# A graph network's residual layers on one core: setup moved into the engine orders, the reciprocal root on ScalarE, the last normalisation on GpSimd

**Profiler page.** How to read it: one execution, slowest core, us unless ns; L and a number is a source line. 1 busy time by engine, 2 the same in 40 slices (tenths; PEclk the granted TensorE clock), 3 DMA queues, 4 the chain that set the end, 5 groups by cost and what they waited for, 6 DMA issues and landing times.

```text
span 1899.1 us, 26425 instructions
## 1 busy us (share of the span) xinstructions
PE 1677.9 (88%) x7089; PEld 925.7 (49%) x7089; DVE 1672.7 (88%) x5939; ACT 1602.0 (84%) x3137; POOL 1101.8 (58%) x1088
## 2 busy tenths in 40 slices
PE   0889998999999988998899889989999999999983
PEld 0444554445545445554455455556655544444442
DVE  2999999999999988998898888987999889999972
ACT  0468888888888877998898889988999999999992
POOL 0117778333333346875786677577888874555543
PEclk9999999999999988999999999997999999999996
DMA  7101111111111164445668676564663221111100
GB/s 220 33 33 47 43 35 46 35 53 40 41 47 35 46 152 157 125 126 100 118 119 118 97 118 126 101 103 91 114 111 93 86 83 53 43 41 43 36 22 16
DMA packets 144447, 149.22 MB, mean 79 GB/s; under 512 B 47620, under 2 KB 104562, under 8 KB 144044
## 3 DMA queue, kind: packets, MB, share of 16 engines
q1 hardware_dynamic: 116972, 104.69, 18.3%
q0 software_dynamic: 25744, 42.19, 15.8%
q10 hardware_dynamic: 1584, 0.66, 0.1%
HBM read 92.06 MB, written 55.85 MB: 78 GB/s over the span
## 4 chain that ended last, share of the span: by engine, by line
DVE 25%; POOL 21%; PE 19%; ACT 16%; issue 9%; DMA 6%; SPq 2%; POOLq 0%; ACTq 0%; DVEq 0%
PE bank L923 7%; POOL G L677 7%; DVE EL L1220 4%; ACT EL L769 4%; POOL masks L662 4%; DVE EL L1223 3%; ACT S L777 3%; ACT EL L762 3%; DVE EL L1213 2%; POOL row_buf L667 2%; PE bank L911 2%; ACT EL L760 2%; POOL rs L691 2%; POOL rs L685 2%; DVE X L1124 2%
## 5 line engine op out<-in xcount | busy, mean ns | idle before, releaser
L923 PE MATMUL bank<-EL,wT 128*128 128x512 f32 x1476 | 790.8, 633 | 52.3 <-DVE EL L1223 31.8
L769 ACT ACTIVATE EL<-EL 128x512 f32<-128x512 f32 x984 | 592.3, 630 | 38.8 <-DVE EL L1213 31.7
L760 ACT ACTIVATE EL<-bank,cols 128x512 f32<-128x512 f32 x492 | 328.9, 682 | 47.2 <-PE bank L923 25.8
L923 PEld LDWEIGHTS bank<-EL,wT 128*128 128x128 f32 x1476 | 237.0, 191 | 265.7 <-issue 123.6
L762 ACT ACTIVATE EL<-bank 128x512 f32<-128x512 f32 x492 | 288.3, 592 | 77.2 <-PE bank L923 57.3
L677 POOL DMA_INDIRECT G<-totals,meta x300 | 300.8, 1003 | 84.8 <-issue 81.3
L1223 DVE SCALAR_TENSOR_TENSOR EL<-EL,bank 128x512 f32<-128x512 f32 x492 | 330.5, 676 | 17.6 <-ACT EL L769 15.3
L1220 DVE SCALAR_TENSOR_TENSOR EL<-bank,cols,EL 128x512 f32<-128x512 f32 x369 | 270.6, 741 | 32.6 <-ACT EL L769 31.3
L691 POOL TENSOR_TENSOR rs<-ve,minus_half 128x4 f32<-128x4 f32 x123 | 132.1, 1074 | 205.1 <-DVE ve L1197 203.2
L685 POOL TENSOR_TENSOR rs<-ve,minus_half 128x4 f32<-128x4 f32 x123 | 134.7, 1096 | 189.7 <-DVE ve L1173 187.6
L1213 DVE TENSOR_SCALAR EL<-EL 128x512 f32<-128x512 f32 x492 | 208.4, 431 | 30.2 <-ACT EL L760 27.8
(11 more groups left out here) (177 smaller groups left out, 2633.1 us busy)
## 6 DMA issues: line engine op xcount, KB each, us to landing
X<-in_x SPq DMA_DIRECT2D x98, 256.0 KB, 2.7
out<-S SPq DMA_DIRECT2D x98, 256.0 KB, 2.3
totals<-G SPq DMA_DIRECT2D x75, 256.0 KB, 3.3
G<-sorted_src SPq DMA_DIRECT2D x1, 6400.0 KB, 20.0
row_buf<-sorted_src SPq DMA_DIRECT2D x25, 256.0 KB, 3.4
X<-totals SPq DMA_DIRECT2D x25, 256.0 KB, 2.8
row_buf<-in_src SPq DMA_DIRECT2D x1, 6250.0 KB, 19.5
G<-totals,meta POOLq DMA_INDIRECT x300, 4.3
```

The lines of the kernel that those rows point to most:

```text
L760: act.activation(EL[c], bank[:, site_bank(arg, k), :], ACT.Exp, bias=cols[:, SITE_COL[k]:SITE_COL[k] + 1]).then_inc(act_done[c], 1)
L769: act.activation(EL[c], EL[c], ACT.Ln, bias=1.0).then_inc(act_done[c], 1)
L923: pe.matmul(bank[:, to, :], wT[:, w_at, :], EL[c], start=False, stop=True, skip_group_check=True).then_inc(pe_done[c], 1)
```

**Timings so far.**

- time, median of 3 runs: 1909.99 us (1904.56 to 1911.23)
- profiled execution, its time / its span: 1900.94 us / 1899.1 us
- PE (TensorE) busy: 1677.9 us, 88%
- DVE (VectorE) busy: 1672.7 us, 88%
- ACT (ScalarE) busy: 1602.0 us, 84%
- POOL (GpSimd) busy: 1101.8 us, 58%
- granted TensorE clock, mean: 0.972
- L685, L691, L716: GpSimd powers, 128x4, 271 of them: 134.7 + 132.1 + 28.4 us
- L677, L701, L650, L662, L672, L667: gathers and scatters issued by GpSimd: 300.8 + 103.2 + 101.2 + 99.3 + 99.0 + 98.4 us

**Computes.**

```python
x = layernorm(x + lightgcn(x, edge_weight, src, dst, 3))   # three hops of weighted segment sums, summed with x
s = softplus(x)
u = softplus(s @ Wi.T + bi)
msg = softplus(s[dst] @ Wj.T + bj) * (edge_attr @ Wg.T)
u = u + segment_sum(msg, src)
for k in range(3):
    h = softplus(softplus(u) @ W1[k].T + b1[k])
    u = u + h @ W2[k].T + b2[k]
out = layernorm(x + gate * s + softplus(u) @ Wv.T + bv)
```

**Patch.** Setup: the loads, the bias split and the index columns become tasks that the planner places in the engine orders; the attributes are loaded in 25 pieces; each engine's order begins on its own (the planner counts with the times in BEGIN), and the waits for biases sit at their first users. The transposed weights go through banks 4 to 7, so that banks 0 to 3 are open to the orders. Reciprocal root: ScalarE takes the logarithm of variance plus epsilon and then exp(-0.5 x), two 128x4 operations, in place of VectorE's add and GpSimd's power; this holds for both normalisations and for the messages. Last normalisation: four operations on GpSimd with two scalars each, straight from mean and reciprocal root, so the shift operation falls away; the messages' own normalisation stays on ScalarE. The planner's spans, lags and priorities are changed too, and so are the orders that it makes.

```diff
-        HOP, PATIENCE = 0.06, 0.05
+        HOP, PATIENCE = 0.06, 0.01
+        BEGIN = {"sp": 0.7, "pool": 3.0, "act": 12.5, "pe": 11.0, "dve": 3.8}
...
-            sp.dma_start(payload[:, 0:FULLT, 4:PW], attr[0:FULLT * P].rearrange("(t p) f -> p t f", p=P)).then_inc(attr_loaded, 16)
...
-            sp.wait_ge(bias_parts, 1)
-            for part in range(3):
-                sp.dma_start(bias3[part:part + 1, :, :], bpart[:, part, :, :]).then_inc(bias_ready, 16)
...
+                elif op == "payload in":
+                    first, end = arg * TPG, min(arg * TPG + TPG, FULLT)
+                    sp.dma_start(payload[:, first:end, 4:PW], attr[first * P:end * P].rearrange("(t p) f -> p t f", p=P)).then_inc(attr_loaded, 16)
...
+                elif op == "bias rows":
+                    sp.wait_ge(bias_parts, 1)
+                    for part in range(3):
+                        sp.dma_start(bias3[part:part + 1, :, :], bpart[:, part, :, :]).then_inc(bias_ready, 16)
...
+        task("sp", "columns", None, "columns", 3)
+        task("sp", "rows", None, "rows", 4)
+        task("sp", "rows wide", None, "rows wide", 8)
+        task("dve", "gate", None, "gate", 0, ("sp", "columns", None))
+        task("dve", "split", None, "split", 0, ("sp", "columns", None))
+        task("sp", "bias rows", None, "bias rows", 0, ("dve", "split", None))
...
+        for g in range(EG):
+            task("sp", "payload in", g, "payload in", PAYLOAD_DUE + g * PAYLOAD_LAG)
...
-
-            pe.wait_ge(idx_ready, 1)
-            pe.wait_ge(bias_ready, 48)
...
+                        if arg < CHAINS:
+                            pe.wait_ge(bias_ready, 48)
...
-                    pool.tensor_tensor(rs[c][:, 0, :], ve[c][:, 0, :], minus_half[:], ALU.pow).then_inc(pool_front[c], 1)
...
+                if op == "norm":
+                    of, use, c = of_group(arg)
+                    Yc = y_of(use, c, of)
+                    pool.wait_ge(act_tail[c], after(ACT_TAIL, use, "rstd 2"))
+                    for j in range(TPG):
+                        last = pool.tensor_scalar(Yc[:, tile(j)], Yc[:, tile(j)], mv[c][:, 1, j, 0:1], rs[c][:, 1, j:j + 1], ALU.subtract, ALU.mult)
+                    last.then_inc(normed[c], 1)
...
+                    act.activation(rs[c][:, 1, :], mv[c][:, 1, :, 1], ACT.Ln, bias=eps[:, 1:2]).then_inc(act_tail[c], 1)
...
+                    act.activation(rs[c][:, 1, :], rs[c][:, 1, :], ACT.Exp, scale=-0.5).then_inc(act_tail[c], 1)
...
-                    dve.tensor_scalar(ve[c][:, 0, :], mv[c][:, 0, :, 1], EPS / 4, None, ALU.add).then_inc(dve_front[c], 1)
...
-                    dve.tensor_scalar(ve[c][:, 1, :], mv[c][:, 1, :, 1], EPS, None, ALU.add).then_inc(dve_tail[c], 1)
```

More of the change, by code:

```diff
@@ L166, in gnn_kernel @@
         mv = [sb(f"mv{c}", [P, 2, TPG, 2]) for c in range(CHAINS)]
-        ve = [sb(f"ve{c}", [P, 2, TPG]) for c in range(CHAINS)]
-        shift = [ve[c][:, 1, :] for c in range(CHAINS)]
+        shift = [sb(f"shift{c}", [P, TPG])[:] for c in range(CHAINS)]
         rs = [sb(f"rs{c}", [P, 2, TPG]) for c in range(CHAINS)]
-        minus_half = sb("minus_half", [P, TPG])
+        eps = sb("eps", [P, 2])
         iotas, consts = sem("iotas"), sem("consts")
@@ L201, in gnn_kernel @@
         ms = {k: sem(f"msg_{k}") for k in
-              ("v", "stats", "mean", "var", "rstd", "turn", "x1", "xT", "exp_s", "s", "lin", "exp", "log", "sp",
+              ("v", "stats", "mean", "log var", "rstd", "turn", "x1", "xT", "exp_s", "s", "lin", "exp", "log", "sp",
                "attrT", "attr_copied", "g", "msg", "ends", "ends_taken")}
-        act_done, dve_done, pe_done, pool_done = ([sem(f"{e}_done{c}") for c in range(CHAINS)] for e in ("act", "dve", "pe", "pool"))
-        dve_front, pool_front = ([sem(f"{e}_front{c}") for c in range(CHAINS)] for e in ("dve", "pool"))
+        act_done, dve_done, pe_done = ([sem(f"{e}_done{c}") for c in range(CHAINS)] for e in ("act", "dve", "pe"))
+        dve_front, act_front = ([sem(f"{e}_front{c}") for c in range(CHAINS)] for e in ("dve", "act"))
+        act_tail = [sem(f"act_tail{c}") for c in range(CHAINS)]
         dve_tail, turned, normed = ([sem(f"{e}{c}") for c in range(CHAINS)] for e in ("dve_tail", "turned", "normed"))
@@ L260, in gnn_kernel @@
-                "ln": (0.53, 0.63), "copy": (0.50, 0.60), "small": (0.25, 0.35), "tiles act": (1.37, 1.48), "four": (0.44, 0.83), "lin": (0.86, 1.07),
+                "attr": (0.06, 2.5), "source rows": (0.06, 3.5), "first rows": (0.06, 2.5), "table out": (0.06, 3.5), "gather": (1.28, 4.3),
+                "tiny": (0.07, 0.20), "stats": (0.77, 0.86), "mean": (0.26, 0.35), "turn": (0.08, 0.16), "tiles": (1.03, 1.12),
+                "add": (0.60, 0.68), "max": (0.597, 0.68), "max bias": (0.66, 0.745), "cap": (0.335, 0.42), "exp": (0.478, 0.597), "exp bias": (0.57, 0.685),
@@ L261, in gnn_kernel @@
+                "ln": (0.522, 0.63), "copy": (0.466, 0.58), "small": (0.25, 0.35), "tiles act": (1.54, 1.64), "tiles pool": (1.20, 1.35), "four": (0.44, 0.83), "lin": (0.86, 1.07),
                 "lin bias": (1.375, 1.58), "y": (2.30, 2.53), "products": (0.89, 1.12), "products bias": (1.40, 1.63), "hot four": (1.57, 1.65),
-                "count": (0.96, 1.24), "scan": (2.2, 2.3), "offsets": (0.5, 0.7), "table": (3.5, 3.6), "hot one": (0.39, 0.47), "hot rows": (1.35, 1.42),
-                "cum": (0.24, 0.52), "place": (0.86, 1.03), "rank": (0.78, 0.86), "pos": (0.3, 0.4), "near": (2.4, 2.5)}
@@ L264, in gnn_kernel @@
-        GROUP_LAG, STEP_LAG = 9.1, 0.77
+                "count": (0.88, 1.2), "scan": (2.2, 2.3), "offsets": (0.5, 0.7), "table": (3.5, 3.6), "hot one": (0.39, 0.47), "hot rows": (1.21, 1.29),
+                "cum": (0.22, 0.5), "place": (0.86, 1.03), "rank": (0.62, 0.70), "pos": (0.3, 0.4), "near": (2.4, 2.5), "copy four": (1.01, 1.13),
+                "bit": (0.06, 0.165), "columns": (5.9, 7.9), "rows": (3.2, 5.5), "rows wide": (0.4, 20.0), "payload in": (1.2, 4.0), "gate": (0.9, 1.0),
+                "split": (2.6, 2.7), "bias rows": (1.9, 3.8), "ints": (0.9, 1.0), "turn five": (1.2, 1.5), "columns out": (1.2, 1.3), "payload": (0.5, 0.6)}
@@ L265, in gnn_kernel @@
+        GROUP_LAG, STEP_LAG = 9.5, 0.83
+        TAIL_SET, TAIL_LAG = 6, 9.1
         tasks, free_banks = {}, []
@@ L304, in node_tasks @@
                     z = ("dve", ("max", 0), i)
-                step("act", ("exp", k), "exp" + bias(k), z)
+                step("act", ("exp", k), "exp" + bias(k), z, ("dve", "gate", None) if k in CAPPED and i < CHAINS else None)
                 if k in CAPPED:
@@ L311, in node_tasks @@
                     to_u = STEPS[k][0] != U
-                    step("pe", ("lin", k), "lin" if to_u else "lin bias", ("dve", ("max", k), i), takes=None if to_u else (i, k + 1))
+                    step("pe", ("lin", k), "lin" if to_u else "lin bias", ("dve", ("max", k), i),
+                         ("sp", "bias rows", None) if i < CHAINS and not to_u else None, takes=None if to_u else (i, k + 1))
             step("pe", "y", "y", ("dve", LAST, i), takes=(i, "y"))
-            step("dve", "add", "add", ("pe", "y", i), old("dve", "var 2", i), frees=(i, "y"))
+            step("dve", "add", "add", ("pe", "y", i), old("act", "log 2", i), frees=(i, "y"))
             step("dve", "stats 2", "stats", ("dve", "add", i))
[L316 to L320, removed]
+            norm = norm_at(i)
+            was = (norm_at(i - CHAINS), "norm", i - CHAINS) if use else None
+            step("dve", "mean 2", "mean", ("dve", "stats 2", i), was)
+            step("act", "log 2", "tiny", ("dve", "mean 2", i), was)
+            step("act", "rstd 2", "tiny", ("act", "log 2", i))
             if norm == "act":
-                step("dve", "turn", "turn", ("pool", "rstd 2", i))
+                step("dve", "turn", "turn", ("act", "rstd 2", i))
                 step("act", "norm", "tiles act", ("dve", "turn", i))
             else:
-                step("dve", "norm", "tiles", ("pool", "rstd 2", i))
+                step(norm, "norm", "tiles pool" if norm == "pool" else "tiles", ("act", "rstd 2", i))
             if of == "node":
@@ L365, in rank_tasks @@
             for g in range(EG):
-                task("dve", "count hot", g, "hot four", g * HOT_LAG, ("dve", "count hot", g - 1) if g else None, ("pe", "count", g - 2) if g > 1 else None)
+                task("dve", "count hot", g, "hot four", g * HOT_LAG, ("dve", "count hot", g - 1) if g else ("dve", "columns out", None), ("pe", "count", g - 2) if g > 1 else None)
                 task("pe", "count", g, "count", g * HOT_LAG, ("dve", "count hot", g), ("pe", "count", g - 1) if g else None)
@@ L372, in rank_tasks @@
             task("pe", "base", None, "lin", EARLY, ("dve", "table", None))
-            move_tasks("ptr", None, ("sp", "table", None))
+            move_tasks("ptr", None, ("sp", "table", None), ("dve", "payload", None))
             for g in range(EG):
```

(136 more changed lines are left out.)

132 lines of the change are left out of this document (38 added, 94 removed).

**Outcome.** The edit cost 0.63% of the run time.

The changed kernel takes 1920.33 us (median of nine runs, 1915.35 to 1924.67); the kernel before took 1906.89 us in the same series (nine runs, 1901.62 to 1912.31). The ratio is 1.0063, with a 95% interval of 1.0043 to 1.0083: slower by 0.6%, where 3.5% faster had been forecast.

A forecast was written before the change was run, and what follows sets the result against it. The prediction took the SyncE queue to bound the start and nearly full engines (VectorE early, ScalarE and TensorE late) the rest; 28 + 16 + 10 + 12 = 66 us off 1910 us gave 1844 us, range 1795 to 1890 us.

The forecast's parts named there:

- The step that failed: the price of GpSimd's operations: Last normalisation on GpSimd: four two-scalar operations per group at perhaps 0.25 to 0.35 us each, so GpSimd is relieved.
- The start: Kernel start: waits moved to their users let orders begin at about 13 us, not 47.10; 28 us counted as gained.
- The relief of VectorE and ScalarE: Group work after the start: VectorE's relief gives 16 us, ScalarE's 10 in the late stretch, stretches between another 12.
- The rival that was named: SBUF: GpSimd's wide operations stall VectorE, some 130 us more work, ending near 1950 us; chance of slower 0.07.

**Why the prediction was wrong.**

**The main cause.** The four GpSimd operations of the last normalisation take 3.55 us per group, and the planner that fixes every engine's order counted 1.20 us. Nothing else had to be changed to turn the result: with 3.40 us in that one constant, the same instructions took 1838 us in place of 1920 us (0.9623 of the kernel before, interval 0.9567 to 0.9678), and with 2.30 us, half-way, they took 1868 us. GpSimd was busy for 1241 us with either the wrong or the right price. With the wrong one, normalisations came later than the other orders had them: GpSimd makes up 35% of the chain that ended last, against 22% with 2.30 us and 14% with 3.40 us. That the delay went on through SyncE's queue, where stores waited 675 us for normalisations against 272 us and loads of later groups stood behind them, is read from the traces and not shown by a run of its own.

**The step that failed: the price of GpSimd's operations.** The prediction took 0.25 to 0.35 us for a 128x128 operation with two scalars, from a 128x128 iota of 0.237 us, and concluded that GpSimd is relieved, as it loses two powers of 1.08 us per group. The trace has 0.89 us on average and 0.782 us at the least, also with VectorE idle. GpSimd's work grew by 139 us to 1241 us. The Trainium skill, "GPSIMD Engine Reference", section "Elementwise — side-by-side cycle accounting", states about 1.8 cycles per element at 1.2 GHz as the best case of a tight loop on GpSimd. An estimate from it for 128 elements is 0.19 us; this trace's 0.782 us is four times that, so the trace does not bear the figure out as the price of a whole operation. The row that would have priced it right was not in the profile of before: an iota reads no tile and no scalars.

**The step that was missing: what a wrong price does to a fixed order.** The prediction added up what each engine gains or loses, as if orders arranged themselves. The 1.20 us stood in the kernel's own table of spans and agreed with the guess, so it was not questioned. When the 41st group's first normalisation ended, the changed kernel was 21 us ahead of the one before; at the 91st it was 37 us behind.

**The start: gained early, gone at the end.** The forecast was 28 us, with TensorE's orders beginning at about 13 us in place of 47.1. They began early as forecast: the first group's transposes ran from 18.6 us, against 57.1 us before. Then TensorE stood for 15.1 us, because a load of X took 20.1 us behind the broadcast of 6250 KB; the first linear layer came at 34.9 us in place of 59.2, and VectorE did 13 us more work in the first 47.5 us than before (23.0 against 9.8 us). With the root and the last normalisation left as before, the new setup and lags took 1909.9 us against 1910.5 us: the lead of 21 us at the 41st group was down to 3 us at the last. So the term of 28 us came to nothing by the end; why the lead was lost late is open.

**The relief of VectorE and ScalarE: right in kind, and only with fitting orders.** VectorE's busy time fell by 26 us and not by 62. The operations that fell away had lasted 66 us in all; those that stayed lasted 22 us longer in sum, half of it its own two-scalar operation (344 to 367 ns), and neighbouring VectorE instructions overlap in the trace (before, their lengths add up to 2120 us in 1673 us of busy time), so that a small one counts in the busy time with less than its length. ScalarE's fell by 95 us. The small operations on ScalarE take 0.29 and 0.20 us, more than the 0.16 us assumed. With the right price in the planner the sum came out at 1838 us, 6 us from the 1844 us forecast; but its terms had not been right one by one. Against the run with the new setup and lags alone, 1910 us, the root and the last normalisation brought 72 us where 38 had been counted, and the start brought nothing where 28 had been, so the nearness is partly chance.

**The rival that was named: small.** The prediction feared that GpSimd's wide operations and VectorE's stop each other, for up to 130 us. Two runs that differ in 492 such GpSimd operations on unused data, and in the orders made with them, show VectorE busy for 1649.0 us without and 1665.2 us with them: 16 us.

**Why removing GpSimd's work does not help either.** With the last normalisation on ScalarE and the root there too, the kernel took 2119 us. No step of the groups is then left in GpSimd's order during the hops, its gathers run back to back and land after 12.6 us, and a load of X is waited for up to 28.2 us. 450 us of unused operations in GpSimd's order, tied to each group's progress, brought the gathers back to 4.0 us and the kernel to 1966 us. With the root left to VectorE and GpSimd's powers, and the last normalisation on ScalarE as well, the gathers landed after 3.9 us and the kernel took 1910 us, so the powers can pace the gathers too. The Trainium skill, "DMA: Bandwidth & Descriptors", section "Queues, rings and completion order", says that each DMA engine takes turns, packet by packet, between the queues for which it has work. By that alone one would expect a load to go on beside the gathers; the measured wait of 28.2 us, for a load in SyncE's queue and not in that of the gathers, says that turns did not keep it short here.

**What to carry to other kernels.**

Where engine orders are fixed from a table of durations, a new kind of operation needs its measured time in that table before the change is judged; here the one number was worth 82 us. Price an operation from a row with the same engine, operands and scalars, not from one that only has its shape. And before work is taken off an engine that also issues transfers, ask what paced those transfers: let loose, they can delay the loads that everything else waits for.

**What the runs showed of the hardware that was not expected.**

- A 128x128 float32 operation with two per-partition scalars takes 0.782 us at the least on GpSimd, and 0.91 us on average where VectorE works beside it for most of its time; VectorE's takes 0.344 us in the kernel before.
- Three hundred gathers of 128 rows of 512 bytes, issued at some 1.25 us each, filled the DMA engines (76% busy from 855 to 1140 us, against 57%): median 12.6 us to landing against 4.0 us when other GpSimd work lay between them, and less moved (85 against 103 GB/s).
- GpSimd's wide operations cost VectorE 16 us in 1649, far less than a stop.
